# Self-attention by batch in a fused transformer layer, with four heads' scores and products side by side

## The diff under test

- Output projection of batch 0 in the cross-attention is issued between "normalise" and "fold" of the last stage; the addition of its bias to x1 moves there too, and that of the self-attention's output bias goes from VectorE to GpSimd.
- Queries, keys and values are projected one batch at a time (128 columns for queries and keys); the transposed normalised rows are copied by ScalarE.
- Scores of the four head groups of a batch are issued with oc outside and the group inside; so are the products with V, for which all of a batch's probabilities are kept (PTS 3 to 8).
- The second output projection is issued in halves between transpositions; every engine gets a new written-out order.
- ScalarE executes one-element activations ahead of each change of function; loads of swk, swv, swo, the expert biases and the first expert are issued earlier, and the on-chip buffers are placed in another order.

```diff
         def order(s):
-            ends = [("rb", s), ("normalise", s), ("fold", s)]
+            ends = [("rb", s), ("normalise", s), ("oproj", 0), ("fold", s)]
...
-            sp.wait_ge(a_done, STAGES * OC)
             for n, (w, src) in enumerate(((swk, awT[1]), (swv, awT[2]), (swo, awT[3]))):
                 sp.dma_start(w[:, :, :], src).then_inc(late_w[2 + n], 16)
...
+            sp.wait_ge(s_mm, STAGES * UNITS)
...
+            def self_q(b):
+                pe.wait_ge(late_w[1], 16)
+
+                pe.wait_ge(xT_out, B + b + 1)
                 for oc in range(IC):
-                    mm = plain(S[:, 2 * n + oc // 2, (oc % 2) * TOK:(oc % 2 + 1) * TOK],
-                               lambda ic: w[:, ic, oc * P:(oc + 1) * P], lambda ic: xnT[:, ic, :])
...
+                    mm = plain(self_bank("q", b)[:, oc * T:(oc + 1) * T],
+                               lambda ic: swq[:, ic, oc * P:(oc + 1) * P], lambda ic: xnT[:, ic, b * T:(b + 1) * T])
+                mm.then_inc(sq_mm, 1)
...
+            def self_scores(b):
+
+                pe.wait_ge(sq_out, b + 1)
+                pe.wait_ge(sk_out, b + 1)
+                if b == 0:
                     pe.wait_ge(causal_made, 2)
+                    pe.wait_ge(x1_done, B)
+                for g in range(HPC):
+                    if b > 0:
+                        pe.wait_ge(ss_exp, g + 1)
+                    nc.tensor.matmul(S[:, g, :], ident_r[:, :], causal_r[:, :].unsqueeze(1).to_broadcast([P, IC, T]),
+                                     start=True, stop=False)
                 for oc in range(IC):
+                    for g in range(HPC):
+                        mm = nc.tensor.matmul(S[:, g, oc * T:(oc + 1) * T],
+                                              q_s[g * HD:(g + 1) * HD, oc, b * T:(b + 1) * T],
+                                              k_s[g * HD:(g + 1) * HD, oc, b * T:(b + 1) * T],
+                                              start=False, stop=(oc == IC - 1))
+                        if oc == IC - 1:
+                            mm.then_inc(ss_mm, 1)
...
                 for oc in range(IC):
-                    h = HPC * oc + g
-                    mm = nc.tensor.matmul(out_bank[g * HD:(g + 1) * HD, oc * T:(oc + 1) * T],
-                                          v_s[:, b, h * HD:(h + 1) * HD], pt_s[:, n % PTS, oc, :], start=True, stop=True)
+                    for g in range(HPC):
+                        h = HPC * oc + g
+                        mm = nc.tensor.matmul(self_bank("o", b)[g * HD:(g + 1) * HD, oc * T:(oc + 1) * T],
+                                              v_s[:, b, h * HD:(h + 1) * HD], pt_s[:, HPC * b + g, oc, :],
+                                              start=True, stop=True)
                 mm.then_inc(so_mm, 1)
...
+            transpose_x(1, 0, xn)
+            self_q(0)
+            transpose_x(1, 1, xn)
+            self_k(0)
             self_v(0)
...
+            self_scores(0)
+            self_q(1)
+            self_k(1)
+            self_transposes(0)
+            self_transposes(1)
+            self_scores(1)
+            self_transposes(2)
+            self_transposes(3)
             self_v(1)
...
+            self_times_v(0)
+            self_transposes(4)
+            self_transposes(5)
+            self_oproj(0, 0)
+            self_transposes(6)
+            self_transposes(7)
+            self_oproj(0, 1)
+            self_times_v(1)
+            self_oproj(1, 0)
+            self_oproj(1, 1)
+            for b in range(B):
+                transpose_x(2, b, xn)
```

More of the change, by code:

```diff
@@ L72 @@
 TB = 3
-PTS = 3
+PTS = 2 * HPC
 PB = 8
@@ L113, in perceiver_kernel @@
         epsc = sb("epsc", [P, 1])
+        spare = sb("spare", [P, 3])
         fold = sb("fold", [P, 2, P])
@@ L167, in perceiver_kernel @@
         late = ExitStack()
[L168 to L171, removed]
+        self_w = ExitStack()
+        swk = sb("swk", [P, IC, D], F32, self_w)
+        swv = sb("swv", [P, IC, D], F32, self_w)
+        swo = sb("swo", [P, IC, D], F32, self_w)
+        self_w.close()
+        e_hi1 = sb("e_hi1", [P, 3, IC, D], F32R, late)
+        rb_v = sb("rb_v", [P, D], F32, late)
         gw = sb("gw", [P, IC, E], F32, late)
@@ L174, in perceiver_kernel @@
         b2s = sb("b2s", [NE, D], F32, late)
+        causal = sb("causal", [P, T], F32, late)
+        causal_r = sb("causal_r", [P, T], F32R, late)
+        ident_r = sb("ident_r", [P, P], F32R, late)
+        xn = sb("xn", [P, B, D], F32, late)
+        xnT = sb("xnT", [P, IC, TOK], F32, late)
+        eraw = sb("eraw", [P, 3, IC, D], F32, late)
+        e_hi0 = sb("e_hi0", [P, 3, IC, D], F32R, late)
+        e_lo0 = sb("e_lo0", [P, 3, IC, D], F32R, late)
+        x3_hi = sb("x3_hi", [P, IC, TOK], F32R, late)
+        x3_lo = sb("x3_lo", [P, IC, TOK], F32R, late)
         sc16 = sb("sc16", [P, B, 2 * E], F32, late)
@@ L206, in perceiver_kernel @@
         self_.close()
-        e_hi1 = sb("e_hi1", [P, 3, IC, D], F32R, late)
         e_lo1 = sb("e_lo1", [P, 3, IC, D], F32R, late)
+        silu = sb("silu", [P, 2, TOK], F32, late)
+        gf = sb("gf", [P, 2, TOK], F32, late)
+        g_hi = sb("g_hi", [P, 2, FC, TOK], F32R, late)
+        g_lo = sb("g_lo", [P, 2, FC, TOK], F32R, late)
         late.close()
@@ L248, in perceiver_kernel @@
         bo_added, oproj_mm, x1_done = sem("bo_added"), sem("oproj_mm"), sem("x1_done")
-        sp_mm = sem("sp_mm")
+        sq_mm, sk_mm, sv_mm = sem("sq_mm"), sem("sk_mm"), sem("sv_mm")
         sq_out, sk_out, sv_out, causal_made = sem("sq_out"), sem("sk_out"), sem("sv_out"), sem("causal_made")
@@ L358, in oproj_bank, with self_bank @@
             return 3 if b == 0 else 1
+        def self_bank(what, b):
+            bank = {"x": (0, 1), "q": (2, 1), "k": (3, 2), "v": (0, 3), "o": (2, 3)}[what][b]
+            return TP[:, bank, :] if bank < 3 else O[:, :]
         def up_bank(f):
@@ L422, in _ @@
             sp.dma_start(rb_v[:, :], rowbias[2].partition_broadcast(P)).then_inc(rb_v_in, 16)
[L424 to L427, removed]
+            sp.dma_start(gw[:, :, :], gateT).then_inc(ffn_small_in, 16)
+            sp.dma_start(ebs[:, :, :, :], eb).then_inc(ffn_small_in, 16)
+            sp.dma_start(b2s[:, :], eb2).then_inc(ffn_small_in, 16)
+            sp.wait_ge(s_mm, STAGES * UNITS)
             def expert(e, slot, first_one, last_one):
@@ L536, in _ @@
                 stage(s)
-            pool.wait_ge(a_done, STAGES * OC)
+            pool.wait_ge(v_mm, STAGES * NCH)
             nc.gpsimd.memset(causal[:, :], 0.0).then_inc(consts, 1)
@@ L541, in _ @@
                                     base=0, pattern=[[-1, T]], channel_multiplier=1).then_inc(consts, 1)
+            pool.wait_ge(row_in, 32)
+            pool.wait_ge(ln_done, 2 * B)
+            nc.gpsimd.tensor_tensor(x1[:, :, :], x1[:, :, :], rb_a[:, :].unsqueeze(1).to_broadcast([P, B, D]),
+                                    ALU.add).then_inc(bo2_added, 1)
             for n in range(B * HPC):
@@ L563, in plain, with transpose_x, oproj @@
                 return mm
[L565 to L572, removed]
+            def transpose_x(n, b, src):
+                pe.wait_ge(ln_done, B * n + b + 1)
+                for ic in range(IC):
+                    mm = nc.tensor.transpose(TP[:, b, ic * P:(ic + 1) * P], src[:, b, ic * P:(ic + 1) * P],
+                                             ident[:, :])
+                mm.then_inc(xT_mm, 1)
+            def oproj(b):
+                if b == 0:
+                    pe.wait_ge(late_w[0], 16)
+                    pe.wait_ge(a_done, STAGES // B * OC)
+                else:
+                    pe.wait_ge(a_done, STAGES * OC)
+                plain(S[:, oproj_bank(b), :], lambda ic: aT[:, ic, b * T:(b + 1) * T], lambda ic: wo_x[:, ic, :]).then_inc(oproj_mm, 1)
             def transpose_queries():
@@ L711, in stage @@
                         fold_outputs(n)
+                    elif what == "oproj":
+                        oproj(n)
                     elif what == "x":
@@ L718, in _ @@
                 stage(s)
[L721 to L731, removed]
@@ L732, in _ @@
-            for n, w in enumerate((swq, swk)):
-                pe.wait_ge(late_w[1 + n], 16)
-                for oc in range(IC):
-                    mm = plain(S[:, 2 * n + oc // 2, (oc % 2) * TOK:(oc % 2 + 1) * TOK],
-                               lambda ic: w[:, ic, oc * P:(oc + 1) * P], lambda ic: xnT[:, ic, :])
-                    if oc % 2:
-                        mm.then_inc(sp_mm, 1)
+            oproj(1)
+            def self_q(b):
+                pe.wait_ge(late_w[1], 16)
+                pe.wait_ge(xT_out, B + b + 1)
+                for oc in range(IC):
+                    mm = plain(self_bank("q", b)[:, oc * T:(oc + 1) * T],
+                               lambda ic: swq[:, ic, oc * P:(oc + 1) * P], lambda ic: xnT[:, ic, b * T:(b + 1) * T])
+                mm.then_inc(sq_mm, 1)
@@ L740, in self_v, with self_k @@
```

(179 more changed lines are left out.)

25 lines of the change are left out of this document (2 added, 23 removed).

## The program it belongs to

```python
x = x + xattn(layernorm(x), ctx, mask)            # 16 heads of 32
x = x + attn(layernorm(x), Wq, bq, Wk, bk, Wv, bv, Wo, bo)
x = x + ffn(layernorm(x), ...)                    # 8 experts, top 2, and a shared one

def attn(x, ...):
    q, k, v = proj(Wq, bq), proj(Wk, bk), proj(Wv, bv)      # 16 heads of 32
    scores = einsum('bhqd,bhkd->bhqk', q, k) / sqrt(32)
    p = softmax(where(causal_mask, -inf, scores))
    return einsum('bhqk,bhkd->bhqd', p, v) @ Wo.T + bo
```

## Baseline

| what | value |
|---|---|
| time of the profiled execution | 606.45 us |
| its span | 604.7 us |
| TensorE busy over the span | 95% |
| VectorE, ScalarE, GpSimd busy | 59%, 44%, 14% |
| TensorE busy in 400-420, 420-430, 430-440 us | 20.00, 8.52, 7.05 us |
| granted clock there (share of 2.4 GHz) | 0.83, 1.00, 1.00 |
| TensorE busy in 520-600 us (experts), granted clock | 80.00 us, 1.00 |
| value projection (8 matmuls) of batch 0 | 3.43 us on the chain of waits |

### One profiled run, no edit

One profiled execution on the slowest core, in us unless ns is written; L12 is line 12 of the kernel. 1 busy time (PEld: TensorE's weight loads), 2 busy tenths in 40 slices (PEclk: granted clock), 3 DMA queues, 4 the chain that ended last, 5 costly groups with the idle time before them and its releaser, 6 DMA issues.

```text
span 604.7 us, 11492 instructions
## 1 busy us (share of the span) xinstructions
PE 576.2 (95%) x4686; PEld 490.1 (81%) x4686; DVE 357.8 (59%) x518; ACT 263.8 (44%) x452; POOL 84.2 (14%) x90
## 2 busy tenths in 40 slices
PE   3998999999999999999999997999879999999997
PEld 3997966999867999768999663867478999999996
DVE  5535775547664566764566745534465776667753
ACT  3214475124673225662245651362255455555521
POOL 4300641001901004601000010012100000000000
PEclk9997999999999999999999998889979999999999
DMA  7778912298521689330876406830023455554400
GB/s 280 230 204 204 228 44 95 78 233 213 140 73 65 169 213 234 82 102 2 192 173 155 179 2 223 304 122 1 0 70 140 152 203 204 208 174 173 139 1 35
DMA packets 34664, 86.75 MB, mean 143 GB/s; under 512 B 5389, under 2 KB 12557, under 8 KB 30360
## 3 DMA queue, kind: packets, MB, share of 16 engines
q1 hardware_dynamic: 25338, 66.25, 37.5%
q10 hardware_dynamic: 9280, 19.86, 10.4%
HBM read 59.33 MB, written 1.59 MB: 101 GB/s over the span
## 4 chain that ended last, share of the span: by engine, by line
PE 85%; DVE 5%; DMA 3%; issue 2%; SPq 2%; ACT 2%; ACTq 1%; DVEq 0%
PE TP L556 29%; PE TP L669 12%; PE O L556 10%; PE S L556 8%; PE O L684 7%; PE S L562 6%; PE S L643 4%; PE TP L562 2%; SPq L389 2%; PE S L757 2%; DMA wraw<-xwT 1%; ACTq L347 1%; DMA kst<-pt 1%; DMA kst<-mask_row 1%; ACT c_hi L903 1%
## 5 line engine op out<-in xcount | busy, mean ns | idle before, releaser
L1116 DVE TENSOR_REDUCE nmx<-S 128x1 f32<-128x1024 f32 x64 | 78.0, 1218 | 18.2 <-PE S L643 18.2
L946 ACT ACTIVATE prob<-S,nmx 128x1024 f32<-128x1024 f32 x64 | 71.7, 1120 | 38.9 <-DVE nmx L1116 38.4
L556 PE MATMUL TP<-c_hi,w_hi 128*128 128x256 f32 x256 | 76.0, 297 | 10.4 <-DVE c_lo L1079 10.4
L669 PE MATMUL TP<-ident,prob 128*128 128x128 f32 x512 | 80.6, 284 | 0.0
L556 PE MATMUL TP<-c_lo,w_hi 128*128 128x256 f32 x256 | 74.1, 289 | 0.0
L556 PE MATMUL TP<-c_hi,w_lo 128*128 128x256 f32 x256 | 74.1, 289 | 0.0
L669 PEld LDWEIGHTS TP<-ident,prob 128*128 128x128 f32 x512 | 54.6, 140 | 21.7 <-issue 17.5
L1160 DVE COPY pt<-TP 128x512 f32<-128x512 f32 x64 | 44.0, 688 | 41.8 <-PE TP L669 41.8
L1226 DVE TENSOR_TENSOR e_lo<-eraw,e_hi 128x2048 fp32r<-128x2048 f32 x27 | 61.7, 2285 | 4.4 <-ACT e_hi L1002 4.3
L556 PE MATMUL TP<-x_hi,e_hi 128*128 128x256 f32 x216 | 61.7, 286 | 1.4 <-DVE x_lo L1284 1.4
L556 PE MATMUL TP<-x_lo,e_hi 128*128 128x256 f32 x216 | 61.5, 285 | 0.0
(11 more groups left out here) (161 smaller groups left out, 1204.6 us busy)
## 6 DMA issues: line engine op xcount, KB each, us to landing
eraw<-w SPq DMA_DIRECT2D x27, 1024.0 KB, 4.7
kst<-pt SPq DMA_DIRECT2D x192, 128.0 KB, 3.2
craw<-ctxT ACTq DMA_DIRECT2D x29, 512.0 KB, 3.8
wraw<-xwT ACTq DMA_DIRECT2D x8, 512.0 KB, 5.2
craw<-ctxT SPq DMA_DIRECT2D x3, 512.0 KB, 8.2
qst<-q_parts SPq DMA_DIRECT2D x18, 64.0 KB
prob<-xwT SPq DMA_DIRECT2D x1, 1024.0 KB, 9.0
q_parts<-prob SPq DMA_DIRECT2D x2, 512.0 KB, 3.1
```

The lines of the kernel that those rows point to most:

```text
L556: mm = nc.tensor.matmul(out_ap, l, r, start=(ic == 0 and n == 0), stop=(ic == IC - 1 and n == 2))
L669: mm = nc.tensor.transpose(TP[:, g % TB, (2 * k + hl) * P:(2 * k + hl + 1) * P], home(2 * p + hl)[:, keys], ident[:, :])
L946: nc.scalar.activation(home(h), S[:, 2 * (u % 2):2 * (u % 2) + 2, :].rearrange("p n k -> p (n k)"), ACT.Exp, bias=nmx[one], accum_out=den[ ...
L1116: nc.vector.tensor_reduce(nmx[:, h // HPC, half, h % HPC:h % HPC + 1], S[:, 2 * (u % 2):2 * (u % 2) + 2, :].rearrange("p n k -> p (n k)"), ...
```

## On the chip

The edit saved 3.6% of the run time.

The changed kernel takes 583.48 us, the median of 4 runs (582.29 to 584.26), against 605.41 us beside it: a ratio of 0.9642, interval 0.9614 to 0.967. The profiled execution of the changed kernel took 582.29 us, with a span of 580.5 us.

The account below looks back on a forecast made before the run. TensorE was taken to set the pace from the end of the cross-attention to the first expert matmul. The terms gave 605 - 20 + 3 = 588 us, taken as 587, range 579 to 596.

Parts of the forecast that it names:

- Scores: Self-attention score matmuls: four row groups overlapping would cut 9.2 to about 3 us, a gain of 6 us, an estimate.
- Products with V: Self-attention products with V: four heads side by side would cut eight heads from 8.5 to 2.6 us, gaining 6 us.
- Entry: After cross-attention: an output projection fills the fold's wait, batch 0's queries run during batch 1's normalisation; about 6 us gained.
- Query and key projections: Self-attention projections: 64 matmuls of 256 columns become 128 of 128, from 15.69 to 18.9 us, 3 us more.
- Tail: End of the stretch before the experts: halves of the output projection fill TensorE's waits, 2 us gained.
- The clock: Self-attention: score bursts idle TensorE behind exponentials, its clock falls; 30 us lost against 20 gained, 615 us; slower 0.03.

## Review

### Why the prediction was right

**Direction and size.** 587 us was forecast, 579 to 596, and 583.5 us came. TensorE did set the pace where the change acts: between the cross-attention's products and the first expert matmul the chain of waits fell from 81.1 to 57.1 us, the whole difference of the spans. These 24.1 us are those of the two profiled executions, against 21.9 us between the medians. The forecast's terms added up to 17 us. Most of what it lacks is a cost set too high (the query and key projections, 4 us) and a gain left out (the value projection at the lower clock, 2.6 us).

**Main cause.** TensorE's order of the small per-head matmuls. The causal and score matmuls went from 12.0 to 4.3 us and the products with V from 7.55 to 2.02 us; together with a value projection that no longer runs at the lower clock (5.99 to 3.43 us) that is 15.8 us of the 24.1. With only the score order put back, each head behind its causal matmul, the changed kernel took 598.6 us instead of 583.5. These 15.1 us are more than the scores and that value projection had gained (10.3 us), because the second batch's heads then stand in a row as well and lose the clock, which in the kernel before they did not. With only the first batch's scores gathered and side by side, the kernel before went from 603.8 to 598.0 us (ratio 0.9925, 0.9894 to 0.9956).

**Scores, 6 us forecast by overlap.** The result was 7.7 us, but the reason was only partly right, and that the size came near is luck: the overlap named is less than half of it. The four row groups do overlap (32 instructions in 1.10 us, against 2.75 us one group after another), which is worth 3.3 us. Of the remaining 4.4 us 0.9 are clock (the 2.00 us group) and 3.5 come from gathering: a head group costs 0.69 us in a row of its like and 1.08 us alone behind a 128-row causal matmul, which then takes 0.42 instead of 0.23 us. The Trainium skill, "TensorEngine Tiling (Array Packing)", section "Key Properties", says that changing the tiling mode drains TensorE; by that rule each change costs a stop, and the 0.39 us per group agree, though no trace shows the stop as such. The Trainium skill, "TensorE: Matmul & The Clock Gate", part 3, "Packing small matmuls", gives 3.07 times for four row groups at 512 columns; at 128 columns the runs show 2.75 / 1.10 = 2.5 times.

**Products with V, 6 us forecast** from four heads' matmuls side by side. 5.5 us came, in the same two halves: 2.8 us from gathering (7.55 to 4.78 us when eight groups run in two rows) and 2.8 us from overlap (4.78 to 2.02 us). With the overlap alone taken away the kernel took 584.9 us, so 1.5 us by medians and 2.1 us in the chain reach the end.

**Entry, 6 us forecast** from one output projection in the wait before the fold and batch 0's queries in that for batch 1's normalisation. 6.2 us in the chain; with the entry alone put back the kernel took 588.7 us, 5.2 us more. The waits named were the right ones, but they are not all of it: 4.0 of the 5.5 us that came back in the chain were waits and 1.5 us the lower clock of the first query projection. Of the 6.2 us, 1.7 are clock too, for the fold and the output projections took 9.7 us in the profiled execution of the kernel before and 8.0 us, in the same order at full clock, in others.

**Query and key projections, 3 us more forecast,** since 64 matmuls of 256 columns became 128 of 128. This term was mis-sized, and it is the largest miss: they took 14.7 us against 15.7, 4 us from the forecast. The 0.147 us per matmul had been read from groups of four transpositions; eight of them in a row took 0.87 to 1.02 us, 0.11 to 0.13 us each, and in a run of 32 a projection matmul of 128 columns takes 0.11 to 0.12 us (3.57 to 3.81 us). And the 15.7 us were not full-clock time: the granted clock was 0.61 from 378 to 381 us and 0.82 from 381 to 384 us, after 3.2 us without work on TensorE in the 4.3 before. At the full-clock rate of that kernel (49 matmuls in the 10.5 us from 384 us) the 64 would take 13.7 us, an estimate: the split cost about 1 us and the clock gave back about 2.

**Tail, 2 us forecast** from halves of the second output projection in the waits there. All the rest of the chain gave 1.2 us, of which 0.5 us is clock (the last transposition took 1.13 us at 0.50 before, 0.67 us after); what the halves of the second output projection bring was not tried by itself.

**The clock was put on the wrong side.** The forecast had it only as a danger: bursts of scores would leave TensorE idle and slow, for 30 us. In fact the kernel before paid it and the change took it away: at 402.7 to 410.7 us the mean granted clock was 0.58, with TensorE counted busy all the time, and in the changed kernel it is 1.00 from 360 to 417 us. With the changed kernel's score matmuls one head group after another, but still behind all the causal ones (2.75 us of narrow matmuls in a row), it stayed at 1.00; putting the causal matmul back between the heads let it fall to 0.50 in each batch, about 8.7 us. The Trainium skill, "TensorE: Matmul & The Clock Gate", section "What's actually happening", says that the clock follows how busy the array has been. The falls after idle stretches agree (0.61 from 378 us); the falls during alternating matmuls, with the profile counting TensorE busy throughout, are not explained by it. Why they come stays open: gathering takes away the changes of shape and also shortens the row from 5.8 to 3.7 us, and between transpositions and products the same changes left the clock at 1.00.

### What to carry to other kernels

Issue matmuls of one tile shape together: first all full-height ones, then all 32-row ones with the row groups innermost, likewise for column groups. Alternating them head by head cost three times here: for the missing overlap (3.3 us), for the change of shape and back (0.5 us per head group, 4.0 us in all) and, once four heads stood in a row, for the lower clock in them and behind them (8.7 us). Have other work ready for TensorE behind a gathered burst, here the other batch's projections; without it the overlap ended in a wait of 1.14 us. Read the clock of the trace before sizing a term from it: the 15.7 us of the query and key projections and the 5.99 us of a value projection were not full-clock times here.

### What was not expected of the hardware

- TensorE's granted clock fell to 0.50 (mean 0.57 over 11.90 us) while the profile shows it busy 11.90 of 11.90 us, in rows of one full-height matmul and eight instructions on 32 rows. The same instructions gathered, in 2.75 or 1.10 us a batch, did not lower it in any kernel that had them so.
- Changing between a 128-row matmul and one 32-row group costs 0.39 us per group on top of 0.69 us of work, as much as the products' change (0.99 us alone, 0.60 us in a row).
- A matmul instruction of 32 rows and 128 columns takes 0.086 us in a row on one row group and 0.034 us when four groups alternate.
- The same changes of shape, with the second batch's heads between transpositions and products, left the granted clock at 1.00 from 411 to 423 us. With the heads of both batches in a row, in the changed kernel's order of batches, the time was 608.5 us, 4.2 us over the kernel before.
